# Attention with whitening on one core: the stream written out once, row maxima by small DMAs, rounded x by a casting DMA

**Profile.** How to read it: one execution, slowest core, us unless ns; L and a number is a source line. 1 busy time by engine, 2 the same in 40 slices (tenths; PEclk the granted TensorE clock), 3 DMA queues, 4 the chain that set the end, 5 groups by cost and what they waited for, 6 DMA issues and landing times. The chain is left out here.

```text
span 2916.8 us, 36646 instructions
## 1 busy us (share of the span) xinstructions
PE 2636.8 (90%) x11395; PEld 1879.9 (64%) x11395; DVE 1948.7 (67%) x2520; ACT 1815.1 (62%) x3212; POOL 1459.5 (50%) x1025
## 2 busy tenths in 40 slices
PE   5999799989998899989998999899989986898988
PEld 3666566656666566656665666566656654776777
DVE  6677667776777677767776777677767643554555
ACT  5777577766676667667765776577757731444444
POOL 3566556665666466646664666466646640111111
PEclk8999999999999999999999999999999985999999
DMA  2222122212221222132212321232122223888885
GB/s 94 99 80 101 59 94 94 94 58 102 90 98 58 96 86 94 65 102 87 94 65 85 104 87 66 88 108 87 66 87 80 73 105 114 301 302 274 302 301 196
DMA packets 95146, 337.93 MB, mean 116 GB/s; under 512 B 11664, under 2 KB 12048, under 8 KB 94992
## 3 DMA queue, kind: packets, MB, share of 16 engines
q1 hardware_dynamic: 76560, 268.80, 27.3%
q0 software_dynamic: 18432, 67.12, 5.9%
HBM read 201.66 MB, written 134.22 MB: 115 GB/s over the span
## 5 line engine op out<-in xcount | busy, mean ns | idle before, releaser
L590 ACT ACTIVATE dump<-ps_scores,neg_max 128x1024 bf16<-128x1024 f32 x512 | 569.7, 1113 | 399.3 <-DVE neg_max L701 396.3
L508 PE MATMUL ps_oy<-e_val,g_val 128*128 128x512 f32 x1536 | 796.0, 600 | 3.7 <-issue 3.7
L604 ACT ACTIVATE e_val<-ps_st 128x512 f32<-128x512 f32 x1024 | 593.3, 598 | 298.5 <-PE ps_st L483 290.7
L701 DVE TENSOR_REDUCE neg_max<-ps_scores 128x1 fp32r<-128x1024 f32 x512 | 623.1, 1218 | 109.6 <-PE ps_scores L435 106.7
L483 PE MATMUL ps_st<-theta,phi 97*128 97x512 f32 x1024 | 466.5, 460 | 118.3 <-issue 58.3
L435 PE MATMUL ps_scores<-phi,theta 96*128 96x512 f32 x1024 | 527.6, 597 | 6.2 <-ACT dump L590 6.2
L808 POOL TENSOR_TENSOR x_lo<-x_raw,x_hi 128x1024 fp32r<-128x1024 f32 x126 | 300.2, 2383 | 352.8 <-ACT x_hi L559 283.3
L831 POOL TENSOR_TENSOR y_split<-y_val,y_split 128x1024 fp32r<-128x1024 f32 x120 | 287.1, 2393 | 219.3 <-DVE y_split L750 217.4
L435 PEld LDWEIGHTS ps_scores<-phi,theta 96*128 96x128 f32 x1024 | 197.9, 194 | 251.2 <-issue 227.5
L818 POOL TENSOR_TENSOR e_lo<-e_val,e_hi 128x512 fp32r<-128x512 f32 x256 | 341.5, 1334 | 20.5
L483 PEld LDWEIGHTS ps_st<-theta,phi 97*128 97x128 f32 x1024 | 197.4, 194 | 239.5 <-ACT e_val L604 123.1
(11 more groups left out here) (173 smaller groups left out, 4831.0 us busy)
## 6 DMA issues: line engine op xcount, KB each, us to landing
x_raw<-in_xT SPq DMA_DIRECT2D x128, 512.0 KB, 3.3
x_nat<-in_xN SPq DMA_DIRECT2D x128, 512.0 KB, 4.2
out<-y_val POOLq DMA_DIRECT2D x128, 512.0 KB, 4.9
y_spill<-y_val SPq DMA_DIRECT2D x120, 512.0 KB, 2.9
theta<-y_spill SPq DMA_DIRECT2D x64, 512.0 KB, 5.0
y_split<-y_spill SPq DMA_DIRECT2D x64, 512.0 KB, 4.8
y_spill<-y_val SPq DMA_DIRECT2D x16, 256.0 KB, 2.0
w_gs<-in_w_g SPq DMA_DIRECT2D x1, 128.0 KB, 2.5
```

What stands on the lines that cost most here:

```text
L508: pe.matmul(acc, g_val[:, u, b, :], e_val[:, q % RING, :], start=first, stop=last).then_inc(s_av, 1)
L590: act.activation(dump[:, k % 2, :], half_of("chunk", k), ACT.Exp, bias=neg_max[:, t % TURNS, j:j + 1].bitcast(F32), accum_out=total[:, t % ...
L604: act.activation(e_val[:, q % RING, :], ps_st[:, q % 2, :], ACT.Exp).then_inc(s_e, 1)
L701: dve.tensor_reduce(neg_max[:, t % TURNS, j:j + 1], half_of("chunk", k), AX.X, ALU.max, negate=True).then_inc(s_max, 1)
```

**Old kernel.**

- median of 3 runs: 2907.9 us (2902.01 to 2918.66)
- profiled execution: 2918.51 us, span 2916.8 us
- TensorE busy: 2636.8 us (90%)
- VectorE busy: 1948.7 us (67%)
- ScalarE busy: 1815.1 us (62%)
- GpSimd busy: 1459.5 us (50%)
- DMA: 95146 packets, 337.93 MB, mean 116 GB/s
- subtraction for `x_lo` on GpSimd: 2383 ns each, 126 times
- rounding of x on ScalarE: 1.03 us in a timeline of the stream

**Computes.**

```python
# x: (16, 64, 64, 256); w_theta, w_phi: (256, 32); w_g: (256, 128); w_out: (128, 256)
theta = einsum('bhwc,cd->bhwd', x, w_theta).reshape(B, H * W, -1)
phi = maxpool2x2(einsum('bhwc,cd->bhwd', x, w_phi)).reshape(B, H * W // 4, -1)
attn = softmax(einsum('bnd,bmd->bnm', theta, phi), axis=-1)
g = maxpool2x2(einsum('bhwc,cd->bhwd', x, w_g)).reshape(B, H * W // 4, -1)
y = sigma * einsum('...c,cd->...d', einsum('bnm,bmd->bnd', attn, g), w_out) + x
# second layer, over all b * w * h positions n of y
f = y.T - mean
ff = (1 - EPS) * (f @ f.T / (n - 1)) + EPS * eye(c)
L = cholesky(ff, lower=True)
out = (inv(L) @ f) * gamma + beta
```

**Change tried.** The stream's group is now all 16 images, so the loop with its barriers is gone: after the opening the program holds one long block. The transposes of the row maxima on TensorE and the copies of the rows on ScalarE are gone: SyncE moves each of the four columns of a tile, 128 numbers of 4 bytes, from `neg_max` into the row of `theta` by a DMA. The rounding of x on ScalarE is gone: GpSimd issues a second load of x, which casts to fp32r as it goes, and the subtraction that makes `x_lo` stands six steps behind a projection instead of three. The load of `x_raw` waits for that subtraction as before.

```diff
-    GROUP = 2
+    GROUP = B
...
+                    def turn_max(t):
+                        if NC * (t + 1) > CHUNK0:
+                            sp.wait_ge(s_max, NC * (t + 1) - CHUNK0)
+                        if t >= 2 * TILES:
+                            sp.wait_ge(s_st, MB * (t - 2 * TILES + 1))
+                        u, place = t // TILES % 2, t % TILES
+                        for j in range(NC):
+                            cols = slice(place * NT + j * P, place * NT + (j + 1) * P)
+                            sp.dma_start(theta[SHIFT:SHIFT + 1, u, cols].bitcast(F32),
+                                         neg_max[:, t % TURNS, j:j + 1].bitcast(F32)).then_inc(s_row[t % 2], 16)
...
                         if b == 5 and t >= 1:
                             store_y(t - 1)
                             if t + 2 < tiles:
                                 load_xn(t + 2)
+                        if b == 6 and t + 2 < rows:
+                            turn_max(t + 2)
...
-                        for j in range(NC):
-                            last = pe.transpose(ps_oy[0:1, (t + 1) % 2, j * P:(j + 1) * P].bitcast(F32R),
-                                                neg_max[:, t % TURNS, j:j + 1], ident_r[:, :])
-                        last.then_inc(s_rowT, 1)
...
                         if b == 0 and t >= 2:
-                            pe.wait_ge(s_row, t - 1)
+                            pe.wait_ge(s_row[t % 2], 16 * NC * (t // 2))
...
-                    def split_x(k):
-                        act.wait_ge(s_xt[k % 2], 16 * (k // 2))
-                        act.wait_ge(s_g, k - 1)
-                        act.copy(x_hi[:, k % 2, :, :], x_raw[:, k % 2, :, :]).then_inc(s_xhi, 1)
...
-                    def copy_row(t):
-                        act.wait_ge(s_rowT, t + 1 - ROW0)
-                        u, place = t // TILES % 2, t % TILES
-                        act.copy(theta[SHIFT:SHIFT + 1, u, place * NT:(place + 1) * NT],
-                                 ps_oy[0:1, (t + 1) % 2, :]).then_inc(s_row, 1)
...
+                    def round_x(k):
+                        pool.wait_ge(s_g, k - 1)
+                        ahead, place = divmod(PROJ0 + k, TILES)
+                        pool.dma_start(x_hi[:, k % 2, :, :], xT[img + ahead, place]).then_inc(s_xhi[k % 2], 16)
+
                     def split_x(k):
-                        pool.wait_ge(s_xhi, k - 1)
+                        pool.wait_ge(s_xhi[k % 2], XHI0 + 16 * (k // 2))
+                        pool.wait_ge(s_xt[k % 2], 16 * (k // 2))
                         pool.tensor_tensor(x_lo[:, k % 2, :, :], x_raw[:, k % 2, :, :],
                                            x_hi[:, k % 2, :, :].bitcast(F32), ALU.subtract).then_inc(s_xlo, 1)
...
                     if opening:
                         for k in range(2, TILES + 2):
+                            round_x(k)
                             split_x(k)
...
-                        _n, kind, k = at_step.get(q - 3, (None, None, None))
-                        if kind == "project" and k + 2 < loads:
-                            split_x(k + 2)
+                        for before in (2, 6):
+                            _n, kind, k = at_step.get(q - before, (None, None, None))
+                            if kind == "project" and before == 2 and k + 2 < loads:
+                                round_x(k + 2)
+                            elif kind == "project" and before == 6 and k + 2 < loads:
+                                split_x(k + 2)
...
-        with nc.Fori(0, B // GROUP - 1) as group:
-            stream(group * GROUP)
-        stream(B - GROUP, closing=True)
+        stream(0, closing=True)
```

More of the change, by code:

```diff
@@ L97, in attention_whitening_kernel @@
         ident = sb("ident", [P, P])
-        ident_r = sb("ident_r", [P, P], F32R)
         ones = sb("ones", [P, P])
@@ L140, in attention_whitening_kernel @@
         s_first_lo = sem("s_first_lo")
+        s_xhi = [sem("s_xhi0"), sem("s_xhi1")]
         cleared = []
@@ L150, in attention_whitening_kernel @@
         s_xt = [isem("s_xt0"), isem("s_xt1")]
-        s_xhi = isem("s_xhi")
         s_xlo = isem("s_xlo")
@@ L167, in attention_whitening_kernel @@
         s_z = isem("s_z")
-        s_rowT = isem("s_rowT")
-        s_row = isem("s_row")
+        s_row = [isem("s_row0"), isem("s_row1")]
         s_st = isem("s_st")
@@ L225, in _ @@
                 dve.wait_ge(s_const, 6)
-                dve.tensor_copy(ident_r[:, :], ident[:, :]).then_inc(s_const, 1)
                 for buf in range(2):
@@ L298, in stream @@
             if opening:
-                PROJ0, CHUNK0, ROW0 = 0, 0, 0
+                PROJ0, CHUNK0, XHI0 = 0, 0, 0
                 items = numbered([(None, "project")] * TILES + [(None, "turn_g")] + [(None, "chunk")] * LEAD)
             else:
-                PROJ0, CHUNK0, ROW0 = TILES, LEAD, 2
+                PROJ0, CHUNK0, XHI0 = TILES, LEAD, 16 * (TILES // 2)
                 items = [(u * STEPS + step, kind) for u in range(GROUP) for step, kind in image_items()]
@@ L311, in stream @@
             at_step = {step: (n, kind, k) for n, (step, kind, k) in enumerate(items)}
+            place_of = {(kind, k): n for n, (_step, kind, k) in enumerate(items)}
             tiles = GROUP * TILES
@@ L318, in half_of @@
             def half_of(kind, k):
-                n = [(x, y) for _s, x, y in items].index((kind, k))
-                return ps_scores[:, n % 2, :]
+                return ps_scores[:, place_of[kind, k] % 2, :]
             def out_bank(t, half):
@@ L334, in load_xt @@
                         if k >= 4:
-                            sp.wait_ge(s_xhi, k - 3)
                             sp.wait_ge(s_xlo, k - 3)
@@ L354, in _ @@
                             load_xt(k)
+                        for t in range(2):
+                            turn_max(t)
+                        for t in range(2):
+                            sp.wait_ge(s_row[t], 16 * NC)
                         return
@@ L374, in _ @@
                         sp.wait_ge(s_yst[k], 16 * (len(range(k, tiles, 3)) + (k == last % 3)))
+                    for k in range(2):
+                        sp.wait_ge(s_row[k], 16 * NC * len(range(2 + k, rows, 2)))
                 @block.tensor
@@ L397, in project @@
                         if k >= 2:
-                            pe.wait_ge(s_xhi, k - 1)
+                            pe.wait_ge(s_xhi[k % 2], XHI0 + 16 * (k // 2))
                         for cc in range(CC):
@@ L490, in attend @@
                         acc = ps_oy[:, t % 2, :]
[L491 to L494, removed]
+                        if b == 0 and t >= 2:
+                            pe.wait_ge(s_y, 2 * (t - 1))
                         if b == 0 and t % TILES == 0 and t >= TILES:
@@ L518, in project_out @@
                             pe.wait_ge(s_y, 2 * t)
-                            pe.wait_ge(s_row, rows - 2)
                         for k in range(2):
@@ L531, in _ @@
                             item_rest(n)
-                        turn_max(0)
-                        turn_max(1)
                         return
@@ L548, in _ @@
                             item_rest(at_step[q][0])
-                        if b == 6 and t + 2 < rows:
-                            turn_max(t + 2)
                     project_out(tiles - 1, 0)
@@ L615, in _ @@
                                 theta_hi(k - 1)
-                                split_x(k + 1)
                             if k >= 2:
@@ L622, in _ @@
                             exp_sum(k)
-                        copy_row(0)
-                        copy_row(1)
                         return
@@ L631, in _ @@
                             split_o(t - 1)
-                        if b == 7 and t + 2 < rows:
-                            copy_row(t + 2)
                         if q + AHEAD < last_q:
@@ L644, in _ @@
                                 theta_hi(k)
-                            elif kind == "project" and before == 2 and k + 2 < loads:
-                                split_x(k + 2)
                             elif kind == "project" and before == 3:
```

**Effect.** Run time went up by 3.9%.

The changed kernel takes 3024.57 us (median of 4 runs, 3021.62 to 3028.95) against 2909.97 us before: ratio 1.0394, with a 95% interval of 1.036 to 1.0428. It is 4% slower. The profiled execution has a span of 3020.8 us.

A forecast was written before the change was run, and what follows sets the result against it. TensorE's own work and idle time were taken to bound the stream: 2907.9 - 50 - 108 - 10 + 20 is 2760 us, or 2835 with all 75 for late rows; taken nearer the first, 2780 us, range 2725 to 2865.

The forecast's parts named there:

- the term for late rows: In the stream, rows sent behind SyncE's loads of x get tight in half the tiles: 0.6 us per tile, about 75 us.
- the clock at the ends of the groups: After each of seven group ends TensorE runs at granted clock 0.50, then 0.72, wasting about 2.4 + 1.4 us.
- The sentence on the other side: Row late in every tile by 1.8 us: 128 stalls cost 230 us, kernel about 2990 us; slower given 0.13.
- The ends of the groups: Seven ends of a looped group in the stream go, 15.4 us of TensorE idle and slow clock each: 108 us saved.
- The transposes: Four transposes per tile turning the row maxima leave TensorE: 52.3 us of its time, say 50 us saved.
- Rounding x by a load: In the opening, load and GpSimd subtraction replace ScalarE's rounding: 2 to 3 us for each of eight tiles, 20 us lost.
- TensorE's waits for ScalarE: ScalarE loses the rounding of x and row copies but does not bound: about 10 us of TensorE's waits saved.

**Why the prediction was wrong.**

The prediction was 2780 us, faster; the kernel takes 3024.57 us, slower, against 2909.97 us.

**The main cause.** TensorE stands for 188.1 us, in 58 waits of up to 4.7 us, until the row of maxima for its next tile lands, and afterwards computes at a lower granted clock. In about half of the tiles SyncE is held up ahead of the row DMAs: its program has the load of x_raw before them, and that waits for a subtraction on GpSimd which the change puts three steps later. When the wait ends, x_raw, the store of y and the load of x_nat go out within 1.4 us, 1.5 MB, and only then the rows. In a tile in which GpSimd's casting load of 512 KB went out at the same moment they landed after a median of 6.7 us, where those of the next tile, sent 1.1 us after the last large transfer, took 3.0. In the first of these two tiles TensorE wanted the row 10.1 us after its maxima were ready; 5.1 us went by before the first of the four transfers was issued, and 8.9 us more until the last had landed, so TensorE stood for 4.0 us. It takes both the late release and the transfers ahead of the rows. With the rows issued ahead of the store and the load of x_nat, and nothing else changed, the kernel took 2741.5 us with 12.9 us of waits, although SyncE still waited 1034.8 us for the subtraction. With wait and load of x_raw both put five steps later in SyncE's program it took 2744.62 us, without a wait for a row. With the wait left in its place and the load alone put five steps later it took 2880.87 us, with 105.0 us of waits: in the one tile of eight in which a load of x_raw still went out ahead of the rows they were no shorter (63.8 us against 57.7), in the others they fell from 130.4 to 41.2 us. No run moved the subtraction alone, and what GpSimd's load of 512 KB does by itself was not isolated: in the runs at 2741.5 and 2744.62 us it was there and did no harm, and the longest wait of all, 4.7 us, came in a tile in which it had been issued 5.3 us before the rows (1072.76 against 1078.06).

**The step that failed** is the term for late rows. The mechanism was named, SyncE's rows behind a load of x that waits for the later subtraction, in half of the tiles, and it was given 0.6 us per tile, 75 us, and then mostly discounted, without a reason: the forecast of 2780 us holds 20 of the 75. Measured: 188.1 us of standing, 1.47 us per tile (188.1 / 128). That the row is needed about 11 us after its maxima was right (10.1 us in the tile above). But the estimate had no term for the length of the burst: it took a small column's 3.7 us to land beside other transfers as what a row would need, and single rows took up to 7.5, the four of a tile, one issued after the other, 8.9. And it had no term for the clock behind these waits, though it had one for the clock at the ends of the groups. The kernel's matmuls took 2665.5 us busy time against 2569.1 us for the same 10883 in the kernel with the load moved: 96.4 us. In the 4 us after one such wait the granted clock was 0.57 on average, between its two levels of 1.2 GHz (0.50) and 2.4 GHz (1.00), so mostly at the lower; before it, at full work, it was 1.00. The Trainium skill says of this, under TensorE: Matmul & The Clock Gate, in Part 1, on the HAM clock gate, that the half rate is the default and that activity lifts it; by that rule such waits cost more than their length, and the trace agrees with 96.4 us on top of 188.1. The sentence on the other side had the right event, rows late by 1.8 us in every tile, 230 us and 2990 us in all; slower had a chance of 0.13. Its total is near what came, 284.5 us or 2.2 us per tile, but in part by luck: 58 of the 128 tiles waited, for 3.24 us each, and a third of the cost was the clock, which it left out.

**The ends of the groups.** Predicted: 108 us, seven times 11.6 us of idle time and the slow clock after it. With the stream in one block and nothing else changed the kernel went from 2906.3 to 2790.01 us, 116 us. Close.

**The transposes** of the row maxima on TensorE. Predicted: 50 us, from the busy time of 52.3 us of their group. Too much: with them replaced by row DMAs that land in time, and x rounded on ScalarE as before, the kernel went from 2790.01 to 2770.07 us, 19.9 us, and TensorE's busy time fell from 2601.5 to 2573.0 us, by 28.5 us. The busy time of a group of short, overlapping matmuls (52.3 us here) is more than what the engine's own busy time loses when they go. Of the 8.6 us between 28.5 and 19.9, about 5 are TensorE's waits for exponentials, which went from 43.6 to 48.8 us.

**Rounding x by a load.** Predicted: 20 us lost in the opening, 10 us won on TensorE's waits for ScalarE. The opening pays 24.5 us (the transposed scores begin at 93.1 us instead of 68.6). But the stream gains 48.2 us against the kernel with one block alone; TensorE's waits for ScalarE's exponentials, 42.5 us there, are down to 0.3. The net is 24.3 us, from 2790.01 us with one block alone to 2765.72 us with one block and the casting load. So the gain was under-estimated, and the parts add up: 2790.01 - 19.9 - 24.3 is 2745.8 us, and without late rows the whole change takes 2744.62 us, where the prediction had 2760 us.

**The order of the queue.** The Trainium skill says under DMA: Bandwidth & Descriptors, in the section Queues, rings and completion order, that descriptors of one issuing engine are taken in ring order on each DMA engine, with completion not bound to that order. The traces agree as far as they can: the same four small transfers landed after a median of 4.2 us behind the bigger ones, and of 2.8 us when issued ahead of store and load.

**What to carry to other kernels.**

- A small transfer that the pacing engine waits for goes ahead of bulk transfers in the program of the issuing engine, and not behind a wait that it doesn't need. Here one change of order was worth 283 us of 3024.57 us.
- When a wait in a DMA queue is moved later, ask what is released with it in one burst, and how much of it goes out ahead of the smallest urgent transfer. An average rate (134 GB/s over the span here) says nothing of it; the time to landing in that stretch does (6.7 us against 3.0).
- If TensorE waits several us often, add the slow matmuls behind each wait to the sum: here a further half of the waits' length (96.4 us on 188.1).

**What was not expected of the hardware.**

- Issuing four 512-byte transfers from SyncE took 2.41 us when the issue of the last large one had ended 1.1 us before (1133.00 to 1134.11), and 3.28 us right behind three of 512 KB.
- 512 transfers of 128 numbers of 4 bytes do no visible harm to the rest: with them in the stream in place of transposes the packets under 512 B went from 11552 to 85280, and the kernel was 19.9 us faster.
- Taking the rounding of x, about 1 us for each tile, off ScalarE shortened the stream by 48.2 us, although ScalarE was busy for 65% of the span only. It was in the way at the moments at which TensorE needed an exponential: these waits went from 42.5 to 0.3 us.
